# Attention scores of four heads at once, in 32-row strips of TensorE

### What does this kernel compute?

```python
# B, T, C = 8, 512, 128; N_HEAD = 16; NOPE = V_HEAD = 32; ROPE_D = 64; KEEP = 32
nq = rms(x @ w_cq)                                     # 96 latent channels
q = concat([nq @ w_dq_nope, rope(nq @ w_dq_rope)])     # per head 32 + 64
ckv = rms(x @ w_ckv)                                   # 32 latent channels
k1 = concat([ckv @ w_dk_nope, rope(x @ w_krope / N_HEAD)])   # the roped part is shared by all heads
v1 = ckv @ w_dv
sel = x[sorted(top_k(x @ w_imp, KEEP))]
ks, vs = sel @ w_selk, sel @ w_selv                    # rope on 64 of 96
kw, vw = x @ w_wink, x @ w_winv                        # rope on 64 of 96
out = g0 * attn(q, k1, v1, causal=True) + g1 * attn(q, ks, vs, causal=False) \
    + g2 * attn(q, kw, vw, causal=True)                # attn: softmax(q k / sqrt(96)) v
return out @ w_proj
```

### What does the change do?

The order of work is new: a unit is now one query tile of all four heads of a round. Units 0 and 1 (query tiles 0 and 1) hold both arms, the others (tiles 2 and 3) one arm each, so a round has six units of 24 or 12 f32 score matmuls. Head `h` has bank `h` for its scores. q and keys are made with channels on the partitions by three projections, each of one 32-channel component of the four heads; the rope is a product with a table and a sum, and no transposes follow. The scores of a head are three accumulating matmuls of 32 rows in row strip `h`. The picked keys' scores stand beside those of units 0 and 2 in the same banks. Transposed probabilities and all side products take turns in a ring of the banks 4, 5 and 7 in a fixed order (`UNIT_TILES`); VectorE copies six turned tiles of a round and ScalarE the other sixteen. The nope part of the shared keys is now made per head (`k0N`). The presorting of the router's scores is spread in another way, and the buffers of the expert stage lie elsewhere.

```diff
-NU = HPG * TT
+COMPS = 3
+W = HPG * NOPE
+NU = 6
...
+UNIT_QT = [0, 1, 2, 2, 3, 3]
+UNIT_ARMS = [(0, 1), (0, 1), (0,), (1,), (0,), (1,)]
+CHUNKS = [2, 4, 4, 4, 4, 4]
+PICKED_AT = {0: 2 * P, 2: 3 * P}
...
+BANKS = [4, 5, 7]
...
+UNIT_TILES = [
+    ["t51", "qX1", "t53", "t52", "t50"],
+    ["xnT", "x2T", "sX1", "qX2", "t00", "t01", "v1"],
+    ["qN", "t11", "t10", "v3", "t12", "t13", "lg", "cat", "sX2"],
+    ["t21", "t20", "kN", "t23", "proj", "kX2", "t22", "kX1", "gl", "key"],
+    ["t30", "t31", "k0N", "t32", "t33", "imp", "selT"],
+    ["t42", "runs", "sel", "t43", "t40", "ql", "t2", "t41"],
+]
...
-            def q_in(S, t, gn, batch):
...
-                pe.matmul(side_b, nqT[:, tile(t)], wq[:, gn * HPG * HD:(gn + 1) * HPG * HD], start=True, stop=True)\
-                    .then_inc(pe_q.sem, 1)
...
+            def q_in(b, g, name, kind):
+                dst = space(b, g, name, kind, *[(0, 2, "ql")] * (g == NG - 1))
+                pe.matmul(dst, wq[:, (g + 1) % NG, COMP[name]], ql[0:QL], start=True, stop=True).then_inc(pe_q.sem, 1)
...
-            def tq_in(S, t):
-                pe.wait_ge(rope_sum.sem, rope_sum.at(S, t + 1))
-                dst = side if t == 3 else side_b
-                for h in range(HPG):
-                    mm = pe.transpose(dst[:, tile(h)], qk[:, t % 2, h], ident)
-                mm.then_inc(pe_tq.sem, 1)
...
+            def scores(b, g, n, start):
+                it = b * NG + g
+                qt, par, W_ = UNIT_QT[n], g % 2, reach(n)
...
+                if n > 0 or not start:
+                    for pair in range(2):
+                        f = weighed[pair]
+                        pe.wait_ge(f.sem, f.at(it, n) if n else f.at(it - 1, NU))
...
+                for i, arm in enumerate(arms):
+                    for c in range(COMPS):
+                        for h in range(HPG):
+                            if arm:
+                                keys = kC[rows(h), par, c, 0:W_]
+                            else:
+                                keys = sX[rows(h), c, 0:W_] if c < 2 else k0N[rows(h), par, 0:W_]
+                            mm = pe.matmul(bank(h)[:, i * W_:(i + 1) * W_], qC[rows(h), par, c, tile(qt)], keys,
+                                           start=False, stop=True, skip_group_check=True, tile_position=(h * NOPE, 0))
...
+            def space(b, g, name, kind, *also):
+
+
+                before = earlier(g, name, kind)
+                wait_read(b, *([] if before is None else [before]), *also)
+                return bank(BANK[g, name])
...
+            def exponentials(it, n, pair):
+                act.wait_ge(maxed[pair].sem, maxed[pair].at(it, n + 1))
+                W_ = reach(n)
+                for h in range(2 * pair, 2 * pair + 2):
+                    for a in range(len(UNIT_ARMS[n])):
+                        cols = slice(a * W_, (a + 1) * W_)
+                        ins = act.activation(prob[:, n % 2, h, cols], banks[:, h, cols], ACT.Exp,
+                                             bias=nmax[:, n % 2, h, a:a + 1], accum_out=den[:, n % 2, h, a:a + 1])
+                ins.then_inc(weighed[pair].sem, 1)
...
+            def q_turned(b, g, i):
+                name, S = f"qX{i + 1}", b * NG + g + 1
+                dve.wait_ge(pe_q.sem, pe_q.at(S, AT_Q[name]))
+                dve.wait_ge(k_sum.sem, k_sum.at(S, 0))
+                src = bank(BANK[g, name]).unsqueeze(1).to_broadcast([P, 2, T])
+                reads.done(b, g, name, dve.tensor_tensor(tB if i else tA, src, table[:, 1 - i:3 - i], ALU.mult))
```

More of the change, by code:

```diff
@@ new lines @@
+ONE_GROUP = {"x2T": 1, "lg": 1, "runs": 1, "xnT": 2, "cat": 2, "gl": 2, "imp": 2, "ql": 2,
+             "sX1": 3, "sX2": 3, "key": 3, "selT": 3}
+TILES = [(g, name) for g in range(NG) for unit in UNIT_TILES for name in unit if ONE_GROUP.get(name, g) == g]
+SPARE = -len(TILES) % len(BANKS)
+BANK = {at: BANKS[i % len(BANKS)] for i, at in enumerate(TILES)}
+DVE_TILES = [["t51", "qX1", "t52"], ["sX1", "qX2"], ["t11", "lg", "sX2"], ["t20", "proj", "kX2", "kX1"],
+             ["gl", "key", "t32", "t33", "selT"], ["sel"]]
@@ new lines @@
+READ.update({at: ("act", i + 1) for i, at in enumerate(ACT_READS)})
+assert sorted(READ) == sorted(TILES)
+SIDES = ["qX1", "qX2", "qN", "kX1", "kX2", "kN", "k0N", "v3", "v1", "sel"]
+NEXT_BATCH = [at for at in TILES if at[1] in ONE_GROUP and at[0] > 1]
+MISSING = {
+    "first": {(0, f"t5{k}") for k in range(HPG)} | {(0, "proj"), (1, "x2T"), (1, "lg"), (1, "runs")},
+    "mid": set(),
+    "last": set(NEXT_BATCH) | {(NG - 1, name) for name in SIDES},
+}
+MISSING["start"] = set(TILES) - MISSING["last"]
@@ new lines, with __init__, next, done @@
+for _n in range(NU):
+    for _k in CHUNK_ORDER[_n]:
+        AT_TURN[_n, _k] = len(AT_TURN) + 1
+    for _g in range(NG):
+        _by = {}
+        for _unit in (DVE_TILES, ACT_TILES):
+            _of = [x for u in _unit for x in u if x[0] == "t" and x[1:2] == str(_n) and len(x) == 3]
+            if _of:
+                _by[id(_unit)] = _of[-1]
+        LAST_CHUNKS[_g, _n] = list(_by.values())
+class Reads:
+    def __init__(self, eng, flag, order):
+        self.eng, self.flag, self.order, self.n = eng, flag, order, 0
+    def next(self, g, name):
+        assert self.order[self.n % len(self.order)] == (g, name), (self.order[self.n % len(self.order)], g, name)
+        self.n += 1
+        return (self.n - 1) % len(self.order)
+    def done(self, b, g, name, ins):
+        self.next(g, name)
+        ins.then_inc(self.flag.sem, 1)
+    def without(self, b, g, name):
+        n = self.next(g, name)
+        if n or not (isinstance(b, int) and b < 0):
+            self.eng.wait_ge(self.flag.sem, self.flag.at(b, n))
+        self.eng.sem_inc(self.flag.sem, 1)
@@ new lines, in group @@
+                if not start:
+                    att_out(it - 1)
+                if sides:
+                    qN_out(b, g)
+                else:
+                    reads.without(b, g, "qN")
+                exponentials(it, 2, 1)
+                turned_out(b, g, 1, 0)
+                picked_out(it, 2, 1)
+                exponentials(it, 2, 0)
+                if sides:
+                    v3_out(b, g)
+                else:
+                    reads.without(b, g, "v3")
+                turned_out(b, g, 1, 2)
@@ new lines, in group @@
+                if not start:
+                    turn(b, g, 5, 1, kind)
+                if sides:
+                    q_in(b, g, "qX1", kind)
+                if not start:
+                    turn(b, g, 5, 3, kind)
+                    weigh_values(b, *group_before(g), 4)
+                    turn(b, g, 5, 2, kind)
+                    turn(b, g, 5, 0, kind)
+                scores(b, g, 1, start)
+                if g == 1 and not first:
+                    x2T_in(b, kind)
+                if g == 2 and not last:
+                    xnT_in(b, kind)
@@ new lines, in group @@
+                if g == 3 and sides:
+                    shared_in(b, 0, kind)
+                if sides:
+                    q_in(b, g, "qX2", kind)
+                if not start:
+                    weigh_values(b, 0, g, 5)
+                    weigh_selected(b, g).then_inc(summed.sem, 1)
+                turn(b, g, 0, 0, kind)
+                turn(b, g, 0, 1, kind)
+                if sides:
+                    v1_in(b, g, kind)
+                scores(b, g, 2, start)
+                if sides:
+                    q_in(b, g, "qN", kind)
@@ new lines, in group @@
+                if g == 2 and not last:
+                    gl_in(b, kind)
+                if g == 3 and sides:
+                    key_in(b, kind)
+                scores(b, g, 4, start)
+                turn(b, g, 3, 0, kind)
+                turn(b, g, 3, 1, kind)
+                if sides:
+                    k0N_in(b, g, kind)
+                weigh_values(b, 0, g, 2)
+                turn(b, g, 3, 2, kind)
+                turn(b, g, 3, 3, kind)
+                if g == 2 and not last:
+                    imp_in(b, kind)
@@ new lines, in group @@
+                if g == 3 and sides:
+                    selT_in(b, kind)
+                scores(b, g, 5, start)
+                turn(b, g, 4, 2, kind)
+                if g == 1 and not first:
+                    runs_in(b, kind)
+                if sides:
+                    sel_in(b, g, kind)
+                weigh_values(b, 0, g, 3)
+                turn(b, g, 4, 3, kind)
+                turn(b, g, 4, 0, kind)
+                if g == 2 and not last:
+                    ql_in(b, kind)
@@ new lines, in group, with batch @@
+                if g == 3:
+                    sort(2)
+                one_over(it, 5, 0)
+                if g == 0 and not first:
+                    norm_x2(5)
+                if g == 1 and not last:
+                    norm_next(5)
+                if g == 2 and not last:
+                    top_round(chains["p"], b)
+                if g == 3:
```

(8 more changed lines are left out.)

1998 lines of the change are left out of this document (1015 added, 983 removed).

### What does the profiler show before the change?

How to read it: one execution, slowest core, us unless ns; L and a number is a source line. 1 busy time by engine, 2 the same in 40 slices (tenths; PEclk the granted TensorE clock), 3 DMA queues, 4 the chain that set the end, 5 groups by cost and what they waited for, 6 DMA issues and landing times.

```text
span 2341.6 us, 46747 instructions
## 1 busy us (share of the span) xinstructions
PE 2153.1 (92%) x15920; PEld 1477.1 (63%) x15920; DVE 1902.7 (81%) x4086; ACT 1190.8 (51%) x3233; POOL 1084.8 (46%) x873
## 2 busy tenths in 40 slices
PE   5899999989998999899989998999999979958999
PEld 3566666666666676667656666666666634423898
DVE  4478778987898799879987998899888859998565
ACT  2455556545554555555545555555555457835100
POOL 1355455444544455445444544454445547746200
PEclk9899999999999999999999999999999989979999
DMA  4000000000000000000000000000000053412775
GB/s 110 1 2 2 1 6 4 2 4 6 4 1 4 6 4 1 4 6 4 1 4 8 2 2 4 8 2 1 4 8 1 1 189 153 172 80 105 254 229 168
DMA packets 35147, 91.78 MB, mean 39 GB/s; under 512 B 6032, under 2 KB 11792, under 8 KB 34640
## 3 DMA queue, kind: packets, MB, share of 16 engines
q1 hardware_dynamic: 21456, 52.94, 7.4%
q10 hardware_dynamic: 13440, 35.66, 3.8%
HBM read 47.43 MB, written 39.58 MB: 37 GB/s over the span
## 4 chain that ended last, share of the span: by engine, by line
PE 41%; DVE 21%; issue 21%; POOL 14%; ACT 2%; DMA 1%; POOLq 0%; SPq 0%; DVEq 0%; ACTq 0%
PE banks L966 10%; POOL prob L460 9%; PE banks L980 6%; PE banks L1326 4%; PE banks L997 4%; DVE nmax L1496 3%; PE banks L877 3%; PE banks L881 2%; POOL qk L466 2%; DVE pTe L1515 2%; PE banks L888 1%; DVE pTo L1515 1%; ACT prob L650 1%; PE banks L893 1%; PE banks L927 1%
## 5 line engine op out<-in xcount | busy, mean ns | idle before, releaser
L460 POOL TENSOR_TENSOR prob<-prob,rec 128x768 f32<-128x768 f32 (+3 forms) x480 | 622.0, 1296 | 534.5 <-DVE rec L1505 534.3
L650 ACT ACTIVATE prob<-banks,nmax 128x384 f32<-128x384 f32 (+3 forms) x960 | 507.3, 535 | 430.1 <-DVE nmax L1496 428.7
L1496 DVE TENSOR_REDUCE nmax<-banks 128x2 f32<-128x768 f32 (+3 forms) x512 | 417.3, 815 | 89.7 <-PE banks L966 86.7
L980 PEld LDWEIGHTS banks<-cst,prob 128*128 128x128 f32 x2496 | 291.3, 142 | 214.1 <-issue 119.1
L980 PE MATMUL banks<-cst,prob 128*128 128x128 f32 x2496 | 359.6, 277 | 42.3 <-DVE pTe L1515 17.9
L966 PE MATMUL banks<-k1T,qT 128*128 128x128 f32 (+3 forms) x1024 | 375.3, 448 | 0.0
L966 PE MATMUL banks<-k3T,qT 128*128 128x128 f32 (+3 forms) x1024 | 360.8, 434 | 0.0
L1515 DVE COPY pTo<-banks 128x512 f32<-128x512 f32 (+1 forms) x256 | 243.8, 952 | 74.4 <-PE banks L980 72.5
L466 POOL TENSOR_TENSOR qk<-ra,rb 128x512 f32<-128x512 f32 x128 | 176.0, 1375 | 266.6 <-DVE rb L1381 266.6
L966 PEld LDWEIGHTS banks<-k3T,qT 128*128 128x128 f32 x1024 | 185.7, 192 | 101.6 <-issue 61.2
L1515 DVE COPY pTe<-banks 128x256 f32<-128x256 f32 (+1 forms) x256 | 174.9, 683 | 34.7 <-PE banks L980 34.2
(11 more groups left out here) (280 smaller groups left out, 3876.5 us busy)
## 6 DMA issues: line engine op xcount, KB each, us to landing
hidden_dram<-v ACTq DMA_DIRECT2D x32, 512.0 KB, 2.6
hidden_dram<-pTo ACTq DMA_DIRECT2D x32, 512.0 KB, 2.6
qk<-hidden_dram SPq DMA_DIRECT2D x22, 512.0 KB, 4.4
k3T<-hidden_dram SPq DMA_DIRECT2D x22, 512.0 KB, 4.3
pTo<-hidden_dram SPq DMA_DIRECT2D x20, 512.0 KB, 4.2
x2dram<-attT SPq DMA_DIRECT2D x8, 256.0 KB, 2.0
wide<-in_w_up SPq DMA_DIRECT2D x1, 1024.0 KB, 4.8
wide<-in_w_gt SPq DMA_DIRECT2D x1, 1024.0 KB, 7.7
```

Of the source, the lines that this page charges most:

```text
L460: pool.tensor_tensor(p, p, rec[:, u % 2].unsqueeze(2).to_broadcast([P, 2, span(u)]), ALU.mult)\
L650: ins = act.activation(probs(u)[:, a], score_tiles(u)[:, a], ACT.Exp, bias=nmax[:, u % 2, a:a + 1], accum_out=den[:, u % 2, a:a + 1])
L980: mm = pe.transpose(turn_tiles(u)[:, a, tile(kb)], probs(u)[:, a, tile(kb)], ident)
L1496: dve.tensor_reduce(nmax[:, u % 2], score_tiles(u), AX.X, ALU.max, negate=True).then_inc(maxed.sem, 1)
```

### How long did it take before?

| | before |
|---|---|
| time, median of 3 | 2341.94 us |
| profiled execution, its time / its span | 2343.39 us / 2341.6 us |
| TensorE matmul busy | 2153.1 us (92%), 15920 instructions |
| TensorE weight loads | 1477.1 us (63%), 15920 |
| VectorE | 1902.7 us (81%), 4086 |
| ScalarE | 1190.8 us (51%), 3233 |
| GpSimd | 1084.8 us (46%), 873 |
| mean granted TensorE clock | 0.979 of full speed |
| chain that ended last | TensorE 41%, VectorE 21%, issue 21%, GpSimd 14%, ScalarE 2% |

### Faster or slower?

Change in run time: +1.5%.

The kernel became slower by 1.5%: 2378.41 us, median of four runs (2375.34 to 2382.37), against 2341.45 us for the kernel before in the same runs (2339.57 to 2347.42). The ratio is 1.0154, with a 95% interval of 1.0129 to 1.018.

The account below looks back on a forecast made before the run. The prediction took TensorE as nearly always busy before; after, units of 42 us and TensorE's 40 us gave an expected 48 us round. Saving 8.8 us in each of 32 rounds, 280 us, gave 2,070 us, range 1,920 to 2,230 us.

Parts of the forecast that it names:

- a round of 48 us: Batch loop: expected time of a round of four heads after the change, against 56.8 us before.
- What TensorE sheds: Batch loop, TensorE: work saved by strips and dropped transposes, less added matmuls, some 8 to 9 us a round.
- Four row strips run side by side: Score matmuls: strips in four banks overlap, so scores take 13 us a round instead of about 17, 4 us less.
- The projections, the transposes of q and keys and the old picked-key work: TensorE: transposes of q and keys, one projection of q and picked-key transposes go, about 7 us a round.
- picked scores and the per-head nope keys: TensorE: work that the change adds, 2 us a round.
- Nearly TensorE's own sum of 40 us: Batch loop: TensorE's remaining work a round, put at 40 us, close to the 42 us of the six units.
- About 7 us, six times 42 us: Unit in four banks: scores 2.5 us, maximum up to 1.22, four exponentials of 0.68, hand-overs; about 7 us, six units 42.
- VectorE: forecast 9 us less a round: Batch loop, VectorE: sheds about 9 us a round, since two thirds of its copies go to ScalarE.
- The rival of the forecast: Scores: row strips don't overlap, scores take four times 13 us, a round about 79 us, kernel some 3,050; slower: chance 0.12.
- engines that work in order won't meet both: Batch loop: in-order engines miss both the 42 us of units and TensorE's 40 us, so 48 us is expected.

### Why was the prediction wrong?

**The main cause.** The forecast took TensorE as the limit before and, with its work cut, as nearly so after, with a round of 48 us in the place of 56.8. The cut was smaller than forecast, 4.9 us of a round of 57.6, and more than that was taken back. TensorE's waits rose from 3.31 to 6.82 us a round, and the time that it works at the lower clock from 0.75 to 5.95 us, half of which is lost: +3.5 and +2.6 against -4.9, so +1.2 us a round, 28.6 us over the 24 rounds in the middle of the loop. (The first and the last batch became longer by 30 us, 11.7 of it in the first round; what lies ahead of the first scores and behind the last projection became shorter by 26 us.) That TensorE's work doesn't set the round of the changed kernel was shown from both sides: with the value products of four of six units left out (3.6 us less work a round) the kernel took 2,420.0 us in the place of 2,378.4, at a clock of 0.90 in the place of 0.95; with 23 transposes a round more, repeats into the same place (2.5 us more work), it took 2,373.4 us. Whether it set the round before the change wasn't tested.

The Trainium skill ("TensorE: Matmul & The Clock Gate", Part 1, "What's actually happening") states that the throttled clock is the default and that activity releases it. The two runs agree in direction: 0.90 with less work, 0.96 with more. Waits aren't all of it: two kernels that differ only in the rows of their score matmuls (two strips of 32 or of 64) were granted 0.83 and 0.95, and the one at 0.83 waited less, 4.4 us a round against 6.4. No such feedback stood in the forecast's sum.

**What TensorE sheds: forecast 8 to 9 us a round, measured 4.9.** The mechanisms were right, the sizes were not (the sums by line are reduced to the upper clock). Four row strips run side by side: the scores fell from 18.3 to 14.1 us a round, where 17 and 13 were forecast. The projections, the transposes of q and keys and the old picked-key work (transposes, and scores of 1.0 us) fell by 6.3 us, where 7 were forecast. The additions were mis-sized: picked scores and the per-head nope keys cost 3.75 us and not 2, and the causal masks, now of four heads at once, the transposes of probabilities and the value products rose by 1.6 us together, which the forecast did not count; together -5.2 us, the split by line being good to 0.3 us. The 48 records of a unit's picked scores, only 32 columns wide, take 1.36 us, as much as 24 records of 256 columns with 1.40 us.

**"Nearly TensorE's own sum of 40 us", what TensorE has left to do in a round: this step was wrong before any run.** In the kernel before TensorE is busy for 234.65 us of the 250 from 800 to 1050 us, or 53.3 us of a round of 56.8; less 8 to 9 that is 45, and not 40. Measured were 49.0 us, with which a round of 48 us is out of reach.

**"About 7 us, six times 42 us": this is the step that failed most.** With the four banks full of one unit, the next unit's scores wait for the exponentials; the trip of a unit, from its scores to the next unit's, was summed from the durations of single instructions, 42 us for the six units of a round. It measured 58.8 us:

| us a round | forecast | measured in after |
|---|---|---|
| scores of a unit, first to last | 15 | 21.5 |
| last score to first exponential | 7.3 at most | 12.3 |
| first to last exponential | 16.3 | 18.7 |
| last exponential to the next scores | 3.4 (what is left of 42) | 6.3 |

The four stages follow one another, so they add up to the round whatever sets it: the table shows where the time lies and not what holds it. The score stage holds masks and picked scores as well, and 3.8 of its 21.5 us run at the lower clock. The two hand-overs hold other work: VectorE's queue has sorting passes and copies between two maxima, ScalarE's has copies of turned tiles ahead of the exponentials (3.58 us from the scores of unit 3 to its first exponential, though the maximum that it needs was done after 2.36 us; without the wait for the maximum it stayed 3.58 us), and TensorE has side products ahead of the next scores. The trip can't be shortened link by link: without the wait for the maximum the kernel took 2,326.2 us (-52), with two units in flight, each in two banks and its scores in two strips of 64 rows, 2,307.3 (-71, with half of the masks and picked scores left out, too), without the passes that VectorE does between the attention's work to presort the router's scores 2,309.8 (-69). In the middle of the loop that is 1.3 to 2.2 us a round each, where the forecast round lay 11 us lower. With the exponentials put ahead of the copies in ScalarE's queue it took 2,631.3 us, since TensorE then waited for the three side banks. Each of these moves ran into the next queue: without the wait for the maximum and with two units in flight TensorE waited longer for GpSimd's products and VectorE's copies (32.2 us between 600 and 1850 us in the changed kernel, 41.7 and 62.1 in these two), without the sorting passes longer at the starts of units (68.1 us in the place of 59.4).

The Trainium skill ("TensorEngine Tiling (Array Packing)", "PSUM Bottleneck") states that tiling speeds up TensorE but not the reading of PSUM, which may become the limit. In the trace the scores, which were tiled, are 21.5 of the 58.8 us of the six trips; that the reading of PSUM is the limit no run here shows.

**VectorE: forecast 9 us less a round, measured 3.3** (49.6 to 46.3 us, from the busy times between 300 and 1700 us). The copies of turned tiles, which the 9 us were to come from, did go: 13.0 to 3.7 us a round over all their widths. But the sorting passes rose by 4.2 us, 7.6 to 11.9, with the same number of instructions a round, and the rest of VectorE's work by 1.8 us.

**The rival of the forecast,** row strips that don't overlap and 3,050 us, did not come true. The kernel was slower by another way, one that the forecast mentioned ("engines that work in order won't meet both") but priced with 6 us a round only, from 42 to 48, and with no price for the clock.

**What stays open.** Which of the coupled queues (ScalarE's exponentials and copies, VectorE's maxima, copies and sorting, GpSimd's divisions, the three side banks) holds the round at 56 to 59 us was not settled: every link tried is worth 1 to 2 us alone, and they weren't taken away together. What brings the clock down isn't settled either, nor why the first and the last batch became longer.

### What carries over to other kernels?

Here one engine was busy for 92% and the next for 81%, and after 4.9 us a round less work on the first one the hand-overs between queues set the time. A chain of hand-overs is to be summed from starts in a timeline, with what stands between them in each queue, and not from the durations of its own instructions. Work saved on TensorE can be lost again to waits and to its clock, which was granted at 0.90 with less work and 0.96 with more: look at the granted clock of the stretch before counting the saving. To learn whether an engine still sets the time, add some work to it and take some away: here 2.5 us a round more cost nothing, and 3.6 us less gained nothing.

### What did the runs show of the hardware that was not expected?

**VectorE beside GpSimd.** The sorting passes of 128x128 elements, with two inputs in SBUF, took 286 ns each in both kernels when GpSimd had no product or sum running, and on average 459 ns in before and 1,134 ns in after when it had one (117 of 422 passes, the longest 2,443 ns). A round of after has 12 products on GpSimd, six of them of 128x1024, where before had 16, four of them of that size; whether this or the places of the passes makes the difference wasn't tested. The timeline of VectorE and GpSimd in after:

```profile
840.26 0.39 DVE L2129 TENSOR_TENSOR runs<-runs 64x256 f32<-64x256 f32 x1
...
840.42 4.02 POOL L608 TENSOR_TENSOR prob<-prob,rec 128x1024 f32<-128x1024 f32 x2 [5.50 <-DVE rec L1659]
...
840.58 2.11 DVE L2130 TENSOR_TENSOR runs<-runs 64x256 f32<-64x256 f32 x1
...
842.72 2.00 DVE L2129 TENSOR_TENSOR runs<-runs 64x256 f32<-64x256 f32 x1
```

A pass takes 0.39 us just before the products start; the next two take 2.11 and 2.00 us, each about as long as one product of GpSimd (4.02 us for two). The passes took 282.5 us between 300 and 1700 us, where they took 185.7 in before. The Trainium skill ("SBUF — State Buffer", "Who interferes with whom") states that a VectorE instruction with two SBUF inputs contends with a GpSimd instruction that reads SBUF, and that the ports the two share are an exclusive lock; the trace agrees, with 286 ns alone and 1,134 ns beside GpSimd.

**Small matmuls in row strips.** 48 records of 32 rows and 32 columns in four strips took 1.36 us from the first to the next group (957.19 to 958.55 us in the timeline of after). Half as many in two strips, in the kernel with two units in flight and 32-row strips, took the same 1.36 us; its timeline of TensorE:

```profile
907.25 1.53 PE L1168 MATMUL banks<-ksC,qC 32*128 32x32 f32 x24
908.61 0.69 PE L1178 MATMUL banks<-shared,qC 32*128 32x128 f32 x8
```

That is 28 ns a record in four strips and 57 ns in two, both with the clock at its upper level. The number of records in one strip is 12 in both, and so is the time the same; more cases weren't measured.

**The clock and the rows of a strip.** Two kernels with the same order of work, both with scores in two strips, differ in that their score matmuls take 32 or 64 rows a strip: between 300 and 1700 us the clock was granted at 0.83 with 32 and at 0.95 with 64, and the kernels took 2,438.0 and 2,307.3 us. The second was also the one with longer waits on TensorE (6.4 us a round, 4.4 with 32 rows). What of it the clock answers to wasn't tested further.
